# Normalized rows by turning x first and multiplying the inverse deviations in behind, in a two-layer fp32 transformer block on 8 cores

## The chip, the cores and the metric

One Trainium2 chip; the same program runs on 8 cores, each on one of the 8 batch elements (256 tokens of 128 channels, fp32), without any exchange between them. The time is that of the slowest core in microseconds of device time; several executions are made and their median is taken. Engines: TensorE (PE: matmuls; PEld: its weight loads), VectorE (DVE), ScalarE (ACT), GpSimd (POOL), SyncE (SP: DMA issues). Each has its own queue, in order, and they wait for one another by semaphores.

## The reference, cut to what matters

Six residual stages work on x one after the other, and each begins with a layer norm without weights:

```
x = x + 0.5 * ffn(layernorm(x))        # L0: token-shift FFN with sigmoid gate
x = x +       linear(layernorm(x))     # L0: linear attention with retrieval gates
x = x + 0.5 * ffn(layernorm(x))        # the same FFN
x = x + 0.5 * route(layernorm(x))      # L1: windowed attention + routed heavy attention
x = x +       latent(layernorm(x))     # L1: attention with a latent of 32
x = x + 0.5 * route(layernorm(x))      # the same routing stage

layernorm(x) = (x - mean) / sqrt(var + 1e-5)
# route(x): light = local_attn(_ln(x)); s = x . routing_token (two tokens), 50 iterations of
#   a = logk - logsumexp(s + b); b = -relu(s + a)   -> scores, top_k, heavy attention on the picked rows
# linear(x): xn = x * rsqrt(mean(x*x) + 1e-6) * norm_w;  q, k, v, u; running states; m_current = running mean of x
```

The 50 iterations of the router are a fixed point in one number (the level) per routing token: the kernel makes 49 level steps per stage, in two blocks, each step one VectorE operation over two rows of 256 scores with a sum.

## The kernel before, in words

Everything is written by hand, engine by engine, in program order; no scheduler moves anything. x (128 partitions x 2 halves x 128 channels) stays in SBUF through all six stages, and every stage ends with VectorE writing x and raising `x_done`.

The norm is shared. `norm_vector` (L227) on VectorE: statistics of the two halves (`bn_stats` L234, `bn_aggr` L237, semaphore `var`), then a starting value comes from ScalarE (`norm_scalar` L277: logarithm L281, exponential L283, semaphore `root`), a Newton step gives `roots` (L257, L259), and y = (x - mean) * root is written half by half (L265). `extra` asks for a second kind of inverse root, as the linear stage (rms) and the routing stage (layer norm of y, and rms of the picked rows) need: a second Newton step and `scales` (L273), behind y. `turn_y` (L296) on TensorE: `idle` keep-warm matmuls (L289: identity times 256 columns of constants, into a bank that nobody reads), then one or none behind `var`, one or none behind `root`, then the two transposes of y (L304). `copy_y` (L307) on ScalarE copies the turned y from PSUM to `yT` (L309). `pulse` (L294) is the same kind of filler in bf16 with 512 columns. `idle` is 2 for the FFN stages and 5 for the linear, the routing and the latent stage.

What uses the norm first: the FFN projections L322 to L327 (weights mixed by ScalarE, `mix_weights`, between the exponential and the copy of yT in the first stage); in the linear stage the running mean of y (L438), then queries and keys (L442), VectorE's minimum `l_e` (L564), ScalarE's `l_q` and exponentials (L520, L522); in the latent stage L1276 and L1277; in the routing stage the scores of the two routing tokens (L700), which VectorE copies to `r_s` (L1125) and takes the maximum of (L1126), and z = y * scale (L1008), turned (L704) and copied (L1011) for the attention projections (L712).

The routing stage: VectorE sets a base (L1136 to L1138), ScalarE exponentiates the scores (`enter_block`, L976), and the level steps run (L1151): 24 in block 0, 25 in block 1, each waiting for the one before. Between them VectorE does its share of the local attention: the maxima of the scores (`top`, L1112) for pair 0 and 1 ahead of step 9 and 11 of block 0 (`TOP_STEPS`), for pair 2 and 3 around the change of block, and `scale_values` (L1119) at step 3 and 15 of block 1 (`SCALE_AFTER`).

## Time and profile before

| | |
|---|---|
| median of 3 runs | 187.16 us (187.15 to 187.17) |
| the profiled execution | 187.1 us |
| its span, first to last instruction on the slowest core | 185.3 us |
| spans of the eight cores | 184.3 to 185.3 us |
| granted TensorE clock, every core | 1.00 |
| PE busy | 166.8 us (90%) |
| VectorE busy | 123.4 us (67%) |
| ScalarE busy | 76.6 us (41%) |
| GpSimd busy | 21.0 us (11%) |

A large part of what TensorE does is filler (keep-warm matmuls and pulses), so its busy share says little; the waits and the chain say more. Times below are microseconds from the first instruction of the slowest core. Each fp32 matmul appears as two records, so x14 is seven matmuls.

### The profile page before, as it was taken

The numbers are of one execution on the slowest core, as the hardware profiler recorded it, in microseconds if no ns is written. First come the engines' busy times: TensorE is split into PE (matmuls) and PEld (weight loads), VectorE is DVE, ScalarE is ACT, GpSimd is POOL, SyncE is SP. The second block draws the span as 40 slices with busy tenths as digits, with TensorE's granted clock in tenths as the row PEclk, the third lists the DMA queues.
The fourth block names the chain that finished last, engine by engine and source line by source line (L and its number), as shares of the span: only waits on it lengthen the run. The fifth ranks groups of instructions, "written<-read, shape, count | busy, mean of one in ns | idle before, by whom it ended". The sixth has DMA issues, their size and how long they took to land.

```text
span 185.3 us, 3973 instructions; the slowest of 8 cores (184.3 to 185.3 us)
## 1 busy us (share of the span) xinstructions
PE 166.8 (90%) x1566; PEld 107.7 (58%) x1566; DVE 123.4 (67%) x447; ACT 76.6 (41%) x202; POOL 21.0 (11%) x56
## 2 busy tenths in 40 slices
PE   0798988999999999988897999989999999988984
PEld 0596735766475646637575355556665755553852
DVE  0428599847889999954644765311898999995361
ACT  2644630154543555404424535471353436342360
POOL 8030302000001020007001000000000102000600
DMA  6997000000000000000000000000000000000000
GB/s 135 258 319 273 6 4 4 0 0 2 4 0 4 2 0 4 0 0 4 0 0 0 4 2 0 4 0 2 0 0 4 5 0 4 0 2 0 4 0 28
DMA packets 1427, 4.97 MB, mean 27 GB/s; under 512 B 128, under 2 KB 896, under 8 KB 1280
## 3 DMA queue, kind: packets, MB, share of 16 engines
q1 hardware_dynamic: 1264, 4.52, 8.2%
q10 hardware_dynamic: 144, 0.20, 0.6%
q8 instruction: 12, 0.20, 0.4%
q14 instruction: 7, 0.06, 0.1%
HBM read 4.59 MB, written 0.13 MB: 25 GB/s over the span
## 4 chain that ended last, share of the span: by engine, by line
PE 45%; DVE 43%; issue 5%; ACT 3%; DMA 2%; POOL 0%; SPq 0%; DVEq 0%; ACTq 0%
DVE r_part L1151 20%; PE bank L289 7%; PE bank L1317 4%; DVE g_mx L1112 4%; PE bank L712 4%; PE bank L1292 3%; PE bank L294 3%; PE bank L1334 2%; DMA c_sb<-c_dram 2%; PE bank L304 2%; DVE g_oT L1119 1%; DVE a_mx L1443 1%; DVE l_a L594 1%; PE bank L886 1%; PE bank L902 1%
## 5 line engine op out<-in xcount | busy, mean ns | idle before, releaser
L1151 DVE SCALAR_TENSOR_TENSOR r_part<-r_e,r_level,c_sb 2x256 f32<-2x256 f32 x94 | 44.4, 472 | 3.0
L289 PE MATMUL bank<-c_sb 128*128 128x256 f32 x104 | 28.7, 409 | 5.3 <-DMA c_sb<-c_dram 4.9
L289 PEld LDWEIGHTS bank<-c_sb 128*128 128x128 f32 x104 | 19.0, 201 | 9.3 <-DMA c_sb<-c_dram 4.9
L294 PE MATMUL bank<-identb 128*128 128x512 bf16 x78 | 22.7, 381 | 1.6 <-DVE r_part L1151 0.3
L1443 DVE TENSOR_REDUCE a_mx<-bank 128x2 f32<-128x512 f32 x16 | 10.3, 686 | 5.9 <-PE bank L1292 5.9
L294 PEld LDWEIGHTS bank<-identb 128*128 128x128 bf16 x78 | 6.6, 98 | 9.9 <-DVE r_part L1151 4.9
L1387 ACT ACTIVATE wide<-bank 128x512 f32<-128x512 f32 x16 | 8.9, 596 | 6.3 <-PE bank L1321 6.3
L281 ACT ACTIVATE rs_l<-mean_var,c_sb 128x2 f32<-128x2 f32 x6 | 1.8, 296 | 20.7 <-DVE mean_var L237 20.7
L1292 PE MATMUL bank<-a_km,l_a 64*128 64x512 f32 x32 | 9.6, 623 | 0.5 <-DVE a_km L1439 0.5
L1317 PE MATMUL bank<-l_a,a_km 64*128 64x256 f32 x64 | 9.5, 389 | 0.5 <-ACT a_mT L1381 0.5
L1087 POOL TENSOR_TENSOR g_mb<-g_mx,c_sb 128x8 bf16<-128x8 f32 x4 | 1.4, 362 | 70.7 <-DVE g_mx L1112 70.7
L984 ACT ACTIVATE g_p<-bank 128x768 f32<-128x768 f32 x8 | 6.5, 811 | 5.0 <-PE bank L745 5.0
L1112 DVE TENSOR_REDUCE g_mx<-bank 128x4 f32<-128x768 f32 x8 | 7.6, 954 | 0.8 <-PE bank L728 0.6
L1317 PEld LDWEIGHTS bank<-l_a,a_km 64*128 64x128 f32 x64 | 5.2, 186 | 4.9 <-ACT a_mT L1381 1.8
L712 PE MATMUL bank<-g_zT,w_sb 128*128 128x256 f32 x32 | 7.4, 386 | 0.4 <-ACT g_zT L1011 0.4
L712 PEld LDWEIGHTS bank<-g_zT,w_sb 128*128 128x128 f32 x32 | 5.9, 190 | 2.2 <-ACT g_zT L1011 1.4
L739 PE MATMUL bank<-g_q,g_k 64*64 64x192 f32 (+1 forms) x128 | 6.9, 309 | 0.0
L1151 DVE DVE_READ_ACCUMULATOR r_part<-r_e,r_level,c_sb 2x1 f32 x94 | 6.7, 71 | 0.0
L752 PE MATMUL bank<-g_p,g_v 128*32 128x192 f32 x128 | 5.9, 326 | 0.0
L234 DVE BATCH_NORM_STATS2 stats<-x 128x6 f32<-128x128 f32 x12 | 2.9, 285 | 4.3 <-DMA c_sb<-c_dram 4.1
L728 PE MATMUL bank<-g_k,g_q 64*64 64x192 f32 (+1 forms) x128 | 5.7, 305 | 0.0
L309 ACT ACTIVATE yT<-bank 128x256 f32<-128x256 f32 x6 | 2.3, 386 | 7.4 <-PE bank L304 7.4
(291 smaller groups left out, 321.6 us busy)
## 6 DMA issues: line engine op xcount, KB each, us to landing
w_sb<-w_dram SPq DMA_DIRECT2D x1, 2374.5 KB, 16.1
c_sb<-c_dram SPq DMA_DIRECT2D x1, 884.0 KB, 8.3
w_sb<-w_dram SPq DMA_DIRECT2D x1, 385.0 KB, 16.6
w_sb<-w_dram SPq DMA_DIRECT2D x1, 384.5 KB, 8.9
w_sb<-w_dram ACTq DMA_DIRECT2D x1, 193.0 KB, 3.3
c_sb<-c_dram SPq DMA_DIRECT2D x1, 129.0 KB, 3.7
x<-x_dram SPq DMA_DIRECT2D x1, 128.0 KB, 3.5
out_dram<-x SPq DMA_DIRECT2D x1, 128.0 KB, 1.8
```

The lines of the kernel that those rows point to most:

```text
L289: pe.matmul(to[:, 0:T], ident, c_sb[:, 0:T], start=True, stop=True)
L294: pe.matmul(to[:, :], identb[:], identb[:].unsqueeze(1).to_broadcast([P, 4, P]), start=True, stop=True)
L712: ins = pe.matmul(to[:, j * T:(j + 1) * T], w_sb[:, at:at + P], g_zT[:], start=True, stop=True)
L739: pe.matmul(bank[first + j][cells, at:at + hi - lo], g_k[rows, pair, wd * WIN:(wd + 1) * WIN], g_q[rows, pair, lo:hi], start=True, stop=Fa ...
L752: ins = pe.matmul(to[u * E_COLS:(u + 1) * E_COLS, h * WIN:h * WIN + KEYS], stationary(h, u), g_p[:, 2 * s + u // 2, u % 2, h * KEYS:(h + 1 ...
L984: act.activation(g_p[:, pair, :, :], two_banks(TURNED_AT[pair])[:, :, 0:SPAN], ACT.Exp).then_inc(S["p"], 1)
L1112: dve.tensor_reduce(g_mx[:, s, :, :, i].rearrange("p h j -> p j h"), two_banks(SCORES_AT[pair])[:, :, 0:SPAN].rearrange("p j (h k) -> p j ...
L1151: ins = dve.scalar_tensor_tensor(r_part[:], r_e[:, 0:T], level, c("share", ROUTES).to_broadcast([ROUTES, T]), ALU.min, ALU.mult, accum_out ...
L1292: pe.matmul(bank[SCORES_IN[i % len(SCORES_IN)]][:, :], a_f[rows_of(g), 0, h * P:(h + 1) * P], a_km[rows_of(g), 2 * r:2 * r + 2, :], start= ...
L1317: pe.matmul(bank[TURNED_IN[n]][:, s * T:(s + 1) * T], a_km[rows_of(g), 2 * r + s, k * P:(k + 1) * P], a_f[rows_of(g), 0, :], start=True, s ...
L1387: act.activation(a_pT[:, i % PROBS, :, :].rearrange("p s t -> p (s t)"), bank[TURNED_IN[i]][:, :], ACT.Exp)\
L1443: dve.tensor_reduce(a_mx[:, r, h, g, :], bank[SCORES_IN[i % len(SCORES_IN)]].rearrange("p (s k) -> p s k", s=2), AX_X, ALU.max, negate=Tru ...
```

## The change

The norm's result is now made the other way round. x is turned by TensorE (multiplied by the identity) while the statistics run; when they are there, two more matmuls subtract the mean in the same PSUM bank (the mean, spread over the columns, times a negative identity `less_ident`); ScalarE copies the turned, centred x to `xT`. When `roots` is ready, two matmuls spread it over the partitions (`roots` as stationary operand, broadcast, times the identity), and VectorE multiplies `xT` by it into `yT` (`turn`). y itself is written by ScalarE (`normalize`), in the linear and the routing stages alone. The keep-warm matmuls keep their numbers, but stand behind the matmuls that read x, and TensorE waits for `x_done` ahead of these.

The routing scores are taken from `xT` (`early`), copied raw by ScalarE (`r_raw`), and multiplied on two rows; base and `r_z` of block 0 are made at once, and the second Newton step and `scales` follow. In ScalarE's queue the exponential of block 0 stands ahead of z, and that of block 1 ahead of the inverse sums. `TOP_STEPS` goes from (9, 11) to (12, 14), `SCALE_AFTER` from steps 3 and 15 to 4 and 16. In the linear stage queries and keys stand ahead of the running mean, whose copy is split in halves, and `l_m` is summed behind `l_e`.

```diff
-TOP_STEPS = (9, 11)
+TOP_STEPS = (12, 14)
...
             dve.wait_ge(*S("root", 2))
             newton(0, 1)
-            for h in range(HALVES):
-                dve.tensor_scalar(y[:, h, :], x[:, h, :], mean_var[:, h, 0:1], roots[:, 0, h:h + 1],
-                                  ALU.subtract, ALU.mult).then_inc(S["y"], 1)
             if extra:
                 n = len(extra)
+                step.then(dve.scalar_tensor_tensor(mean_root[:], mean_var[:, :, 0], -1.0, roots[:, 0, :], ALU.mult, ALU.mult))
+                S.steps["bias"] = step.sem, step.n
                 dve.tensor_tensor(deviation[:], rs_v[:, 0, :], roots[:, 0, :], ALU.mult)
                 step.then(dve.tensor_scalar(rs_n[:, 1:n + 1, :], rs_v[:, 1:n + 1, :], -0.5, None, ALU.mult))
+            between()
+            if extra:
                 dve.wait_ge(*S("root", 4))
                 newton(1, n)
...
+        def turn(dve, S):
+
+            dve.wait_ge(*S("xT", 1))
+            dve.wait_ge(*S("xT_psum", 2))
+            dve.tensor_tensor(yT_now, xT[:], bank[1][:, 0:T], ALU.mult).then_inc(S["yT"], 1)
...
-        def turn_y(pe, S, idle, late=1):
+        def turn_x(pe, S, idle, late=1, spread=P, early=None):
+            for h in range(HALVES):
+                pe.matmul(bank[0][:, h * P:(h + 1) * P], x[:, h, :], ident, start=h == 0, stop=False, skip_group_check=True)
             keep_warm(pe, bank[7], idle)
             pe.wait_ge(*S("var", 1))
+            pe.wait_ge(mixed, 1)
+            for h in range(HALVES):
+                ins = pe.matmul(bank[0][:, h * P:(h + 1) * P], mean_var[:, h, 0:1].to_broadcast([P, P]), less_ident[:],
+                                start=False, stop=h == HALVES - 1, skip_group_check=True)
+            ins.then_inc(S["xT_psum"], 1)
             keep_warm(pe, bank[7], late)
             pe.wait_ge(*S("root", 2))
             keep_warm(pe, bank[7], late)
-            for h in range(HALVES):
-                pe.wait_ge(*S("y", h + 1))
-                ins = pe.transpose(bank[0][:, h * P:(h + 1) * P], y[:, h, :], ident)
-            ins.then_inc(S["yT_psum"], 1)
-
-        def copy_y(act, S):
-            act.wait_ge(*S("yT_psum", 1))
-            act.activation(yT_now, bank[0][:, 0:T], ACT.Copy).then_inc(S["yT"], 1)
+            if early:
+                pe.wait_ge(*S("xT", 1))
+                early()
+            pe.wait_ge(*S.steps["roots"])
+            for h in range(HALVES):
+                ins = pe.matmul(bank[1][0:spread, h * P:(h + 1) * P], roots[:, 0, h:h + 1].to_broadcast([P, spread]), ident,
+                                start=True, stop=True)
+            ins.then_inc(S["xT_psum"], 1)
+
+        def copy_x(act, S, n):
+            act.wait_ge(*S("xT_psum", 1))
+            act.activation(xT[:], bank[0][:, 0:T], ACT.Copy).then_inc(S["xT"], 1 if n > 1 else 2)
+
+        def normalize(act, S):
+            act.wait_ge(*S.steps["bias"])
+            for h in range(HALVES):
+                ins = act.activation(y[:, h, :], x[:, h, :], ACT.Identity, bias=mean_root[:, h:h + 1], scale=roots[:, 0, h:h + 1])
+            ins.then_inc(S["xT"], 1)
...
-            turn_y(pe, S, 5)
+            pe.wait_ge(*S("x_done", 0))
+            turn_x(pe, S, 5)
+            keep_warm(pe, bank[7], 1)
...
             norm_scalar(act, S, 3)
-            copy_y(act, S)
+            act.wait_ge(*S("s_psum", 1))
+            act.activation(r_raw[:], bank[2][0:ROUTES, 0:T], ACT.Copy).then_inc(S["raw"], 1)
+            normalize(act, S)
+            enter_block(0)
+            act.wait_ge(*S("xT", 2))
...
+            def route_scores():
+                dve.tensor_copy(r_s[:, T:T + 1], c("start", ROUTES))
+                dve.wait_ge(*S("raw", 1))
+                dve.wait_ge(*S("xT_psum", 2))
+                dve.tensor_tensor(r_s[:, 0:T], r_raw[:], bank[1][0:ROUTES, 0:T], ALU.mult).then_inc(S["yT"], 1)
+                dve.wait_ge(*S("yT", 1))
+                step.then(dve.tensor_reduce(r_smax[:], r_s[:, 0:T], AX_X, ALU.max))
+                lower_base(0)
```

`copy_x` is called in `norm_scalar`, between the first exponential and the second logarithm. The `x_done` wait stands in front of `turn_x` in every stage but the first. `turn_x` in the second FFN stage has `idle` 2 and `late` 1, in the first 2 and 0.

On TensorE, from the end of the first FFN stage to queries and keys of the linear stage (L442, now L470). Before:

```order
L289 MATMUL bank<-c_sb 128x256 [waits masks_loaded,lin_loaded]
L289 MATMUL bank<-c_sb 128x256 x4
L289 MATMUL bank<-c_sb 128x256 [waits norm_var]
L289 MATMUL bank<-c_sb 128x256 [waits norm_root]
L304 MATMUL bank<-c_sb,y 128x128 [waits norm_y] x2
L438 MATMUL bank<-y,c_sb 128x256
L442 MATMUL bank<-l_wqk,yT 128x256 [waits norm_yT,weights_normed]
```

And now:

```order
L310 MATMUL bank<-c_sb,x 128x128 [waits norm_x_done,masks_loaded,lin_loaded]
L310 MATMUL bank<-c_sb,x 128x128
L301 MATMUL bank<-c_sb 128x256 x5
L315 MATMUL bank<-less_ident,mean_var 128x128 [waits weights_mixed,norm_var]
L315 MATMUL bank<-less_ident,mean_var 128x128
L301 MATMUL bank<-c_sb 128x256
L301 MATMUL bank<-c_sb 128x256 [waits norm_root]
L326 MATMUL bank<-c_sb,roots 128x128 [waits vector_steps]
L326 MATMUL bank<-c_sb,roots 128x128
L301 MATMUL bank<-c_sb 128x256
L470 MATMUL bank<-l_wqk,yT 128x256 [waits norm_yT,weights_normed]
```

The five keep-warm matmuls had no wait for x and now stand behind one; the matmuls of mean and roots are behind them. (Of queries and keys one of two rows is shown.)

On VectorE, in the routing norm, from what follows the writes of y (before) to the first level step. Before:

```order
L257 SCALAR_TENSOR_TENSOR rs_t<-rs_e,rs_n 128x1 [waits norm_root,vector_steps]
L257 SCALAR_TENSOR_TENSOR rs_t<-rs_e,rs_n 128x1 x3
L259 SCALAR_TENSOR_TENSOR roots<-rs_t,rs_e 128x4 [waits vector_steps]
L273 TENSOR_TENSOR scales<-roots,deviation 128x4 [waits vector_steps]
L1123 COPY r_s<-c_sb 2x1 [waits route_scaled]
L1125 COPY r_s<-bank 2x256 [waits route_s_psum]
L1126 TENSOR_REDUCE r_smax<-bank 2x1
L1136 TENSOR_SCALAR r_base<-r_s,r_smax,c_sb 2x1 [waits vector_steps]
L1137 TENSOR_SCALAR r_z<-r_s,r_base 2x257 [waits vector_steps]
L1138 TENSOR_SCALAR r_base_ln<-r_s,r_smax,c_sb 2x1
L1140 RECIPROCAL h_in<-scales 128x2 [waits vector_steps]
L1151 SCALAR_TENSOR_TENSOR r_part,r_level<-r_e,c_sb 2x256 [waits route_exp]
```

And now:

```order
L1158 COPY r_s<-c_sb 2x1 [waits vector_steps]
L1161 TENSOR_TENSOR r_s<-r_raw,bank 2x256 [waits norm_xT_psum,route_raw]
L1163 TENSOR_REDUCE r_smax<-r_s 2x1 [waits norm_yT]
L1153 TENSOR_SCALAR r_base<-r_s,r_smax,c_sb 2x1 [waits vector_steps]
L1154 TENSOR_SCALAR r_z<-r_s,r_base 2x257 [waits vector_steps]
L1155 TENSOR_SCALAR r_base_ln<-r_s,r_smax,c_sb 2x1
L258 SCALAR_TENSOR_TENSOR rs_t<-rs_e,rs_n 128x1 [waits norm_root,vector_steps]
L258 SCALAR_TENSOR_TENSOR rs_t<-rs_e,rs_n 128x1 x3
L260 SCALAR_TENSOR_TENSOR roots<-rs_t,rs_e 128x4 [waits vector_steps]
L277 TENSOR_TENSOR scales<-roots,deviation 128x4 [waits vector_steps]
L1179 RECIPROCAL h_in<-scales 128x2 [waits route_scaled]
L1190 SCALAR_TENSOR_TENSOR r_part,r_level<-r_e,c_sb 2x256 [waits route_exp]
```

The scores' product, maximum and base have passed the second Newton step and `scales`, which now stand in front of the first level step.

On ScalarE, the first stage's norm. Before:

```order
L283 ACTIVATE rs_e<-rs_l 128x2 [waits norm_root]
L364 ACTIVATE f_rest<-w_sb,c_sb 128x1 [waits ffn_loaded]
L364 ACTIVATE f_rest<-w_sb,c_sb 128x1
L367 ACTIVATE f_w<-w_sb 128x128 [waits scalar_steps]
L368 ACTIVATE f_w<-w_sb,f_rest 128x128
L367 ACTIVATE f_w<-w_sb 128x128
L368 ACTIVATE f_w<-w_sb,f_rest 128x128
L309 ACTIVATE yT<-bank 128x256 [waits norm_yT_psum]
L342 ACT_TABLE_LOAD
```

And now:

```order
L293 ACTIVATE rs_e<-rs_l 128x2 [waits norm_root]
L332 ACTIVATE xT<-bank 128x256 [waits norm_xT_psum]
L392 ACTIVATE f_rest<-w_sb,c_sb 128x1 [waits ffn_loaded]
L392 ACTIVATE f_rest<-w_sb,c_sb 128x1
L395 ACTIVATE f_w<-w_sb 128x128 [waits scalar_steps]
L396 ACTIVATE f_w<-w_sb,f_rest 128x128
L395 ACTIVATE f_w<-w_sb 128x128
L396 ACTIVATE f_w<-w_sb,f_rest 128x128
```

The mixing of the weights now stands behind the copy of the turned x.

## Rows read from the trace of the kernel before

**Rows 1.** The page, part 4: chain that ended last, by engine.

```profile
PE 45%; DVE 43%; issue 5%; ACT 3%; DMA 2%; POOL 0%; SPq 0%; DVEq 0%; ACTq 0%
```

**Rows 2.** Timeline, first routing norm: start, duration, engine, line, operation, [idle before].

```profile
42.91 0.42 DVE L357 SCALAR_TENSOR_TENSOR x<-f_g,x 128x256 f32<-128x256 f32 x1
...
45.26 0.16 DVE L259 SCALAR_TENSOR_TENSOR roots<-rs_t,rs_e 128x2 f32<-128x2 f32 x1
45.45 0.60 DVE L265 TENSOR_SCALAR y<-x,mean_var,roots 128x128 f32<-128x128 f32 x2
...
46.24 0.61 DVE L257 SCALAR_TENSOR_TENSOR rs_t<-rs_e,rs_n 128x1 f32<-128x1 f32 x4
...
46.48 0.39 ACT L309 ACTIVATE yT<-bank 128x256 f32<-128x256 f32 x1 [1.38 <-PE bank L304]
...
47.08 0.16 DVE L273 TENSOR_TENSOR scales<-roots,deviation 128x4 f32<-128x4 f32 x1
...
47.55 0.41 DVE L1125 COPY r_s<-bank 2x256 f32<-2x256 f32 x1
...
49.12 3.72 PE L712 MATMUL bank<-g_zT,w_sb 128*128 128x256 f32 x16 [0.22 <-ACT g_zT L1011]
...
49.45 0.47 DVE L1151 SCALAR_TENSOR_TENSOR r_part<-r_e,c_sb 2x256 f32<-2x256 f32 x1
...
54.39 0.96 DVE L1112 TENSOR_REDUCE g_mx<-bank 128x4 f32<-128x768 f32 x1 [0.32 <-PE bank L728]
```

**Rows 3.** Timeline, latent norm.

```profile
95.64 3.19 PE L289 MATMUL bank<-c_sb 128*128 128x256 f32 x14
95.69 0.61 DVE L1206 SCALAR_TENSOR_TENSOR x<-bank,h_half,x 128x128 f32<-128x128 f32 x2 [0.65 <-PE bank L971]
...
98.87 0.58 PE L304 MATMUL bank<-c_sb,y 128*128 128x128 f32 x2
...
100.02 0.67 PE L1276 MATMUL bank<-yT,a_lkv 128*128 128x256 f32 x2 [0.57 <-ACT yT L309]
```

**Rows 4.** Chain that ended last, in order of time: start, duration, piece.

```profile
9.15 0.85 PE bank L322 x2
...
19.18 0.91 PE bank L445 x8
...
34.86 0.62 DVE x L631 x2
...
39.04 0.70 PE bank L322 x2
...
129.71 3.02 PE bank L289 x14
```

**Rows 5.** Timeline, norm and first work of the linear stage.

```profile
13.98 0.43 DVE L357 SCALAR_TENSOR_TENSOR x<-f_g,x 128x256 f32<-128x256 f32 x1
...
18.08 1.10 PE L442 MATMUL bank<-l_wqk,yT 128*128 128x256 f32 x4
...
18.79 0.92 DVE L564 TENSOR_SCALAR l_e<-bank,scales 128x256 f32<-128x256 f32 x2 [0.28 <-PE bank L442]
...
19.30 0.57 ACT L520 ACTIVATE l_q<-bank,c_sb,scales 128x256 f32<-128x256 f32 x1 [0.94 <-DVE l_e L564]
...
20.52 0.41 ACT L522 ACTIVATE l_e<-l_e 128x256 f32<-128x256 f32 x1
```

**Rows 6.** Timeline, first norm and FFN; slowest core, last row core 7.

```profile
4.91 2.07 PE L289 MATMUL bank<-c_sb 128*128 128x256 f32 x4 [4.91 <-DMA c_sb<-c_dram]
...
6.36 0.46 ACT L364 ACTIVATE f_rest<-w_sb,c_sb 128x1 f32<-128x1 f32 x2
...
7.75 0.39 ACT L368 ACTIVATE f_w<-w_sb,f_rest 128x128 f32<-128x128 f32 x1
...
10.65 0.63 PE L326 MATMUL bank<-f_w,yT 128*128 128x128 f32 x2
...
11.02 0.39 PE L326 MATMUL bank<-f_w,yT 128*128 128x128 f32 x2
```

More of the change, by code:

```diff
@@ L225, in then, with norm_vector @@
                 self.eng.wait_ge(self.sem, self.n)
-        NORM_SEMS = "var:2 root:4 y:2 yT_psum yT x_done"
-        def norm_vector(dve, step, S, extra=()):
+        NORM_SEMS = "var:2 root:4 xT_psum:2 xT:2 yT x_done"
+        def norm_vector(dve, step, S, between, extra=()):
             for h in range(HALVES):
@@ L317, in ffn_tensor @@
         def ffn_tensor(pe, S, idle, late, between=None):
-            turn_y(pe, S, idle, late)
+            turn_x(pe, S, idle, late)
             keep_warm(pe, bank[7], 1)
             pe.wait_ge(*S("yT", 1))
-            pe.wait_ge(mixed, 1)
+            pe.wait_ge(mixed, 2)
             pe.matmul(bank[2][:, 0:T], f_w[:, 2, :], yT_now, start=True, stop=False)
@@ L347, in ffn_vector @@
         def ffn_vector(dve, step, S):
-            norm_vector(dve, step, S)
+            norm_vector(dve, step, S, lambda: turn(dve, S))
             dve.wait_ge(*S("k_psum", 1))
@@ L1434, in latent_vector @@
         def latent_vector(dve, step, S):
-            norm_vector(dve, step, S)
+            norm_vector(dve, step, S, lambda: turn(dve, S))
             dve.wait_ge(*S("q_psum", 1))
```

79 lines of the change are left out of this document (42 added, 37 removed), and 4 rows, old and new, of the table ROUTE_SEMS.

## The prediction

> **What bounds the kernel now.** I read the chain of work that ended last first, then the chain in order of time, then the timelines of the six norms, TensorE and the other engines side by side. TensorE and VectorE share the chain almost evenly [rows 1]: outside the two routing stages it goes from engine to engine, and inside them VectorE works through 49 level steps without a pause. Each norm is a relay: statistics and logarithm and exponential, a Newton step (`roots`), two writes of y, two transposes, a copy by ScalarE, the first projection. I call X the moment at which the residual x is written. In the first routing stage X is 43.33, `roots` is done at 45.42, the y writes end at 46.05, the copy of yT at 46.87 [rows 2]. The reader should notice what TensorE does meanwhile: its keep-warm matmuls (L289, 256 columns of fp32) are issued ahead of X. Seven of them take 3.02 us, 0.43 each [rows 4]; in the latent norm they end at 98.83, just when the first y is there [rows 3]. They cost nothing, but only because five of the seven start before or at X: the fourteen records begin at 95.64 and x is complete only at 96.30 [rows 3].
>
> **What is removed and added.** The relay after `roots` loses the y writes (0.60), the transposes and the ScalarE copy, and gets instead two 128-column matmuls that spread `roots` over the partitions and one VectorE product. A fp32 matmul of 128 columns takes 0.91 / 4 = 0.23 [rows 4], so two are 0.45; the product of 128x256 with PSUM I take at 0.41, the price of a 2x256 copy out of PSUM [rows 2]; every VectorE operation on 256 columns in the rows lies between 0.40 and 0.46. By this relay alone the first projection would start about 0.45 us sooner after `roots`. That is the gain that is offered.
>
> **What TensorE now has to do after X.** Turning x needs x. TensorE waits for `x_done` and only then issues, in this order: two matmuls that turn x (0.45), the keep-warm matmuls, two that subtract the mean (0.45), two late keep-warm ones (0.86), the two with `roots` (0.45). The number of keep-warm matmuls in front of the subtraction is still five, now all behind X: 5 x 0.43 = 2.15. With 0.05 for the wait the `roots` matmuls start at X + 0.05 + 0.45 + 2.15 + 0.45 + 0.86 = X + 3.96 and end near X + 4.5, while `roots` itself is there at X + 2.1 [rows 2]. TensorE, which only bridged time before, becomes the latest in the norm. Behind the keep-warm matmuls are queued the subtraction (ScalarE's copy of xT waits for it, and with it the second logarithm and exponential) and the `roots` matmuls (VectorE waits).
>
> The fourteen keep-warm records of the latent norm run as one block, and the transposes start only behind it [rows 3]; I take matmuls to run in the order in which they stand. In the Trainium skill, TensorE: Matmul & The Clock Gate, opening table, the queue has a partial reorder window that pulls weight loads ahead of matmuls in flight; were the matmuls with `roots` to profit from it as a whole, the time would be that of rival 1, and with weight loads alone it is the forecast.
>
> *Latent norm (X = 96.30).* `roots` matmuls end at 100.8, product until 101.25, first projection 101.3 against 100.02 [rows 3]: **+1.3**. All engines then wait for it, so it counts whole. The earlier bias addition on GpSimd (it now waits for the turned x) is hidden in either order.
>
> *Route norms.* Here the routing matmul (0.43) also stands in front of `roots`: it runs 47.29 to 47.72, `roots` matmuls to 48.3, ScalarE copies the raw rows (0.39, as for yT [rows 2]) by 48.3, and VectorE multiplies at 48.4. Before, the copy of the scores began at 47.55 and the first level step at 49.45, 1.90 later [rows 2]. The product keeps that sequence, adds 0.1 because the maximum now waits for it, and the second Newton step and `scales` (46.24 to 47.24, 1.00 [rows 2]), formerly ahead of it, now stand between. First step: 48.4 + 1.90 + 0.1 + 1.0 = 51.4, that is **+1.95**. The one-operation cost of `mean_root` lies in VectorE's wait. ScalarE's normalizing (two operations, each under the 0.39 of the yT copy) hides while VectorE works.
> `scales` comes at 51.15 instead of 47.24 [rows 2], so z, zT, the projections and the scores come 3.9 later: the first scores are ready at 54.39 + 3.9 = 58.3. Top 0 moves from step 9 to step 12, whose turn is 51.4 + 12 x 0.517 = 57.6 (a step is (54.39 - 49.45 - 0.3) / 9 = 0.517). VectorE waited 0.3 there before [rows 2] and now waits 0.7: **+0.4**. The second top, two steps on, finds its scores ready as before. Later both `scale_values` stand one step later, and the inverse sums give way to the second block's exponential; TensorE and ScalarE arrive about 1.55 us (three steps) later relative to VectorE, which the margins there just allow. I put 0 on it and keep 0.5 per stage for the upper end. Per route norm 2.35; the second is the same code behind the same block of seven keep-warm matmuls [rows 4]: **+4.7** for both.
>
> *Linear norm (X = 14.41).* `roots` matmuls end at 18.9, product 19.35, query and key matmuls at 19.4 instead of 18.08 [rows 5]. `scales` now follows the product (0.75 for a Newton step of two operations, roots and scales), so the first minimum starts near 20.15 instead of 18.79 [rows 5]: 1.35. ScalarE, whose copy of the current mean stood before the critical work, now finds the mean matmul behind query and key: done at 20.85, then half the copy (0.25, of 0.39 for 256 columns) and only then the first `l_q` at 21.1 against 19.30; the other half stands between the two heads' halves, 0.25 more. The last exponential ends near 23.0 against 20.93 [rows 5]: **+2.1**. The VectorE sum for l_m, moved behind, lies in that wait.
>
> *Second FFN norm (X = 35.47).* Only two keep-warm matmuls in front: `roots` matmuls end at 38.75, product 39.2, projection 39.25 against 39.04 [rows 4]: **+0.2**.
>
> *First FFN norm.* ScalarE now copies xT, and waits for it, ahead of mixing the weights. Mixing took 6.36 to 8.14 [rows 6]. TensorE starts at 4.91 [rows 6] at the slow rate, one 256-column matmul per 0.85 [rows 4]: x turned 5.8, two keep-warm 7.5, mean 8.4 with its latency 8.6, xT copied at 9.0, weights mixed at 10.8. The projection starts at 10.8, where its matmul was running at 9.15 [rows 4] and started some 0.2 before: +1.85. Against it: a pair of the 128-column projections takes 0.63 on the slowest core and 0.39 on core 7 at nearly the same time [rows 6], so the six projections (3.4 us at the slow rate, 1.7 at the fast one) may win it back if the rate has risen. The new order gives TensorE unbroken work from 4.9 to 10.1; before, it had two keep-warm matmuls (until 6.98 [rows 6]) and then waited for y. I take the fast rate: x then ends at 14.25, **-0.15**; the other end, slow through the projections, is +1.7.
>
> **Sum.** -0.15 + 2.1 + 0.2 + 1.3 + 4.7 = +8.15; with 0.2 for new semaphore waits +8.4. The profiled run took 187.1 us for a span of 185.3, and its median is 187.16, so no correction: 187.1 + 8.4 = **195.5 us**.
>
> **Rivals.**
> 1. *The keep-warm matmuls don't hold anything up* (the other side: the change does only what its name says). The mechanism: all that sits between X and the `roots` matmuls fits into the 2.1 us before `roots`. Then latent gains 0.5, the second FFN 0.4, the first 0.15; linear still loses 0.2 to the split copy (ScalarE's 0.25 twice, less what starts sooner); in the route norms the product starts at 46.05, the first step at 49.05 (-0.4), and the wait at top 0 gives 0.4 back. Sum -0.9: **186.2 us**. It decides if the work of TensorE between X and `roots` is under 2.1 us; I count 4.0, since five keep-warm matmuls alone are 2.15. For it speaks that top 0 was placed three steps later, as if the steps ran ahead of the scores; but `scales` behind the scores does that by itself, in my count too. Chance 0.10.
> 2. *First stage at the slow rate on the slowest core.* The kernel's time is that of the slowest of eight cores, and the cores differ in when the rate rises [rows 6]. +1.8: **197.3 us**. Chance 0.20.
> 3. *The rate falls in the route norms.* After four pulses (until about 49.0) TensorE waits for z until 51.9, 2.9 us, where before `scales` at 47.24 brought z by 48. A fallen rate would double the eight projections (3.72 us in all [rows 2]) and delay top 0 by 3.7 in each route: +7.4, **203 us**. The trace has no such pause behind its first 13 us; the price is that of the slow rate against the fast one [rows 4, 6]. In the Trainium skill, the same page, Why this matters for your kernels, idle gaps between bursts of matmuls bring the clock back to its lower level; by that rule this rival would hold, if the gap were long enough. Chance 0.08.
> 4. *Same mechanism, terms too large*: the linear stage hides part of its 2.1 and the route norms part of their overlap, 191 to 194. Chance 0.12.
>
> **How the numbers follow.** The forecast, 195.5 (194.0 to 196.8 by itself), has 0.50. 192.5 to 198.5 holds it, rival 2 and half of rival 4, about 0.8. A measurement can tell about 0.2% from no change. Faster by over 0.2%: most of rival 1, 0.08; within 0.2%: 0.02; slower: 0.90.
>
> **What would show it.** In the profile after: in the latent norm the keep-warm matmuls start behind X and the `roots` matmuls end near X + 4.5, not X + 2.7; VectorE's product waits for TensorE; the first level step stands near X + 8.1 in both routes (it was X + 6.1), with 0.7 us of waiting at top 0; the last exponential of the linear stage ends 8.6 us after X, against 6.5; the weights of the first stage are mixed at 10.8. I am wrong if the product follows `roots` within 0.7 us, or if TensorE's matmuls overtake one another.

## The result and the profile after

The changed kernel takes **202.22 us** (median of four executions), the kernel before 187.16: ratio 1.0796, 95% interval 1.076 to 1.0833, so slower by 8%. One of the four took 216.87 us with two cores at a clock of 0.86, as the kernel before also did once (201.04 us); the ratios, and from here on the medians, leave such executions out, which makes the changed kernel's median 202.04. The profiled execution took 202.04 us, with a span of 200.2. The forecast was 195.5 (192.5 to 198.5): the sign and the main mechanism it named were there, but the time lies outside the range.

The page of the changed kernel, its head, part 1 and the clock row of part 2, then the chain by engine, and two groups of part 5:

```profile
span 200.2 us, 4124 instructions; the slowest of 8 cores (196.6 to 200.2 us)
...
PE 175.2 (88%) x1630; PEld 118.0 (59%) x1630; DVE 121.6 (61%) x442; ACT 79.8 (40%) x212; POOL 20.9 (10%) x56
...
PEclk9999999999958999999999999999996999999999
...
PE 60%; DVE 26%; ACT 5%; issue 4%; DMA 2%; POOL 0%; SPq 0%; DVEq 0%; ACTq 0%
...
L739 PE MATMUL bank<-g_zT,w_sb 128*128 128x256 f32 x32 | 11.5, 535 | 0.2 <-ACT g_zT L1042 0.2
...
L1142 DVE TENSOR_REDUCE g_mx<-bank 128x4 f32<-128x768 f32 x8 | 7.6, 954 | 6.3 <-PE bank L755 6.2
```

Two things are to be seen. The chain, which TensorE and VectorE shared evenly [rows 1], is now TensorE's at 60%. And the granted clock has two dips, one in each routing stage: the 32 projections take 535 ns each, and VectorE waits 6.2 us at the scores.

The timeline of the first routing norm of the changed kernel (start, duration, engine, line, operation, idle before), which answers to [rows 2]:

```profile
46.25 0.43 DVE L385 SCALAR_TENSOR_TENSOR x<-f_g,x 128x256 f32<-128x256 f32 x1
...
46.78 0.68 PE L310 MATMUL bank<-c_sb,x 128*128 128x128 f32 x4 [1.09 <-issue]
...
47.30 2.32 PE L301 MATMUL bank<-c_sb 128*128 128x256 f32 x10
48.60 0.16 DVE L260 SCALAR_TENSOR_TENSOR roots<-rs_t,rs_e 128x2 f32<-128x2 f32 x1
...
49.91 1.03 PE L301 MATMUL bank<-c_sb 128*128 128x256 f32 x4
50.10 0.38 ACT L332 ACTIVATE xT<-bank 128x256 f32<-128x256 f32 x1 [2.00 <-PE bank L315]
...
51.30 0.60 PE L326 MATMUL bank<-c_sb,roots 128*2 128x128 f32 x4
...
51.83 1.04 PE L306 MATMUL bank<-identb 128*128 128x512 bf16 x4
52.00 0.41 DVE L1161 TENSOR_TENSOR r_s<-r_raw,bank 2x256 f32<-2x256 f32 x1 [2.59 <-PE bank L326]
...
54.59 0.16 DVE L277 TENSOR_TENSOR scales<-roots,deviation 128x4 f32<-128x4 f32 x1
...
54.87 0.45 DVE L1190 SCALAR_TENSOR_TENSOR r_part<-r_e,c_sb 2x256 f32<-2x256 f32 x1
...
55.59 0.69 PE L731 MATMUL bank<-c_sb,g_z 128*128 128x128 f32 x2 [2.73 <-ACT g_z L1039]
```

x is written at 46.68 (X). TensorE turns it at once and then runs ten keep-warm records (five matmuls) for 2.32 us; `roots`, ready at 48.76, waits for its matmuls until 51.30. VectorE stands idle for 2.59 us. The first level step starts at X + 8.19; before it was X + 6.1. Then TensorE, which has only four pulses, waits 2.73 us for z. On this core its clock has fallen by the time z is there. The same stretch, the projections and the first maximum (top 0) of the first routing stage, on the slowest core (5) and then on core 6:

```profile
50.00:60.00 10.00, 7.27 (x26) 4.32 (x25) 7.42 (x32) 4.10 (x11) 0.00 (x0) 0.75 0.00 0
```

```profile
56.94 6.10 PE L739 MATMUL bank<-g_zT,w_sb 128*128 128x256 f32 x16
...
64.59 0.96 DVE L1142 TENSOR_REDUCE g_mx<-bank 128x4 f32<-128x768 f32 x1 [3.58 <-PE bank L755]
```

```profile
55.65 0.44 PE L731 MATMUL bank<-c_sb,g_z 128*128 128x128 f32 x2 [2.72 <-ACT g_z L1039]
...
56.74 3.72 PE L739 MATMUL bank<-g_zT,w_sb 128*128 128x256 f32 x16 [0.22 <-ACT g_zT L1042]
```

The first fence is the window 50 to 60 us of core 5 (length, busy time of PE, PEld, DVE, ACT and POOL, then the granted clock): 0.75, a mean of the two levels, 1.2 and 2.4 GHz. The third is core 6, with the same pause but no fall in this stage: its sixteen records take 3.72 us, on core 5 they take 6.10, and VectorE waits 3.58 us for the first scores. In the first routing stage the clock falls on five of the eight cores (1 to 5), in the second on all eight (core 5's sixteen records take 5.38 us there, core 6's 4.65).

A table by stage, from the start of the statistics of one norm to that of the next (the last one to the end of the span), on the slowest core unless it says otherwise:

| | first FFN | linear | second FFN | route 1 | latent | route 2 and end |
|---|---|---|---|---|---|---|
| before | 9.45 | 21.07 | 7.86 | 52.96 | 33.88 | 55.1 |
| after | 9.80 | 23.53 | 8.46 | 58.31 (core 6: 55.66) | 35.59 | 59.6 |
| difference | +0.35 | +2.46 | +0.60 | +5.35 (+2.70) | +1.71 | +4.5 |
| forecast | -0.15 | +2.1 | +0.2 | +2.35 | +1.3 | +2.35 |

The linear norm of the changed kernel, its product, first minimum and ScalarE's row, which answer to [rows 5]:

```profile
19.57 0.42 DVE L285 TENSOR_TENSOR yT<-xT,bank 128x256 f32<-128x256 f32 x1 [2.33 <-PE bank L326]
...
20.92 0.88 DVE L591 TENSOR_SCALAR l_e<-bank,scales 128x256 f32<-128x256 f32 x2 [0.28 <-PE bank L470]
...
21.71 0.28 ACT L548 ACTIVATE l_mcur<-bank 128x128 f32<-128x128 f32 x1 [2.07 <-PE bank L472]
21.88 0.56 ACT L550 ACTIVATE l_q<-bank,c_sb,scales 128x256 f32<-128x256 f32 x1
22.33 0.41 ACT L552 ACTIVATE l_e<-l_e 128x256 f32<-128x256 f32 x1
22.64 0.28 ACT L548 ACTIVATE l_mcur<-bank 128x128 f32<-128x128 f32 x1
...
23.25 0.43 ACT L552 ACTIVATE l_e<-l_e 128x256 f32<-128x256 f32 x1
```

And the latent norm, which answers to [rows 3]: keep-warm records and `roots` matmuls behind X (104.97), the product and the first projection.

```profile
105.65 2.32 PE L301 MATMUL bank<-c_sb 128*128 128x256 f32 x10
106.95 0.16 DVE L260 SCALAR_TENSOR_TENSOR roots<-rs_t,rs_e 128x2 f32<-128x2 f32 x1
...
109.12 0.61 PE L326 MATMUL bank<-c_sb,roots 128*128 128x128 f32 x4
...
109.86 0.42 DVE L285 TENSOR_TENSOR yT<-xT,bank 128x256 f32<-128x256 f32 x1 [2.75 <-PE bank L326]
...
110.43 0.67 PE L1317 MATMUL bank<-yT,a_lkv 128*128 128x256 f32 x2 [0.27 <-DVE yT L285]
```

### The profile page after: what moved, and what is told of

It is laid out like the page before. It is cut to its first block, busy times and chain, and to the rows that moved or that the text cites. A ratio compares the mean times of both kernels' runs of the same rounds, so it can differ in the third digit from the quotient of the medians.

```text
span 200.2 us, 4124 instructions; the slowest of 8 cores (196.6 to 200.2 us)
## 1 busy us (share of the span) xinstructions
PE 175.2 (88%) x1630; PEld 118.0 (59%) x1630; DVE 121.6 (61%) x442; ACT 79.8 (40%) x212; POOL 20.9 (10%) x56
## 4 chain that ended last, share of the span: by engine, by line
PE 60%; DVE 26%; ACT 5%; issue 4%; DMA 2%; POOL 0%; SPq 0%; DVEq 0%; ACTq 0%
PE bank L301 11%; DVE r_part L1190 11%; PE bank L739 6%; PE bank L1358 4%; PE bank L1333 3%; PE bank L306 3%; PE bank L310 2%; PE bank L779 2%; DVE g_mx L1142 2%; PE bank L1375 2%; DMA c_sb<-c_dram 2%; PE bank L755 2%; PE bank L766 2%; PE bank L315 2%; DVE a_mx L1483 1%
## 5 line engine op out<-in xcount | busy, mean ns | idle before, releaser
L301 PE MATMUL bank<-c_sb 128*128 128x256 f32 x108 | 30.1, 403 | 0.9 <-DVE l_pqk L603 0.9
L306 PE MATMUL bank<-identb 128*128 128x512 bf16 x78 | 21.5, 387 | 0.3
L310 PE MATMUL bank<-c_sb,x 128*128 128x128 f32 x24 | 4.7, 324 | 8.2 <-DMA c_sb<-c_dram 4.8
L739 PE MATMUL bank<-g_zT,w_sb 128*128 128x256 f32 x32 | 11.5, 535 | 0.2 <-ACT g_zT L1042 0.2
L739 PEld LDWEIGHTS bank<-g_zT,w_sb 128*128 128x128 f32 x32 | 8.8, 283 | 3.3 <-ACT g_zT L1042 1.4
L310 PEld LDWEIGHTS bank<-c_sb,x 128*128 128x128 f32 x24 | 3.5, 212 | 8.9 <-DMA c_sb<-c_dram 4.8
L285 DVE TENSOR_TENSOR yT<-xT,bank 128x256 f32<-128x256 f32 x4 | 1.7, 423 | 9.3 <-PE bank L326 9.3
L332 ACT ACTIVATE xT<-bank 128x256 f32<-128x256 f32 x6 | 2.3, 384 | 11.4 <-PE bank L315 11.4
```

Source lines behind the costliest of these rows:

```text
L301: pe.matmul(to[:, 0:T], ident, c_sb[:, 0:T], start=True, stop=True)
L306: pe.matmul(to[:, :], identb[:], identb[:].unsqueeze(1).to_broadcast([P, 4, P]), start=True, stop=True)
L310: pe.matmul(bank[0][:, h * P:(h + 1) * P], x[:, h, :], ident, start=h == 0, stop=False, skip_group_check=True)
L739: ins = pe.matmul(to[:, j * T:(j + 1) * T], w_sb[:, at:at + P], g_zT[:], start=True, stop=True)
```

## The experiments

The theory after the result has two causes that add up: (A) keep-warm matmuls stand behind x in TensorE's queue, in all the norms, and hold `roots` up; (B) in the routing norms `scales` comes late, TensorE pauses before z, and its rate falls. The rivals are that the wait itself or the new relay costs the time, or that ScalarE's and VectorE's order does. Ratios are to the kernel before, run on the same chip.

### e1: the kernel before, with its keep-warm matmuls behind x

```diff
+            pe.wait_ge(*S("x_done", 0))
             turn_y(pe, S, 5)
```

(in the linear, routing and latent norms)

> The kernel before, with one thing taken from the change: in the linear, the routing and the latent norm TensorE waits for x_done ahead of its five keep-warm matmuls. Nothing else is changed. Theory A (the keep-warm matmuls behind X make TensorE the latest in the norm): seven of them end at X + 3.06 where the first y is there at X + 2.45, so each of the four norms is 0.5 to 0.55 us later; 187.2 + 2.1 = 189.3 us. Rival B (TensorE has room there, the added time of the change comes from its other parts): 187.2 us.

Measured: 188.66 us, ratio 1.0082 (1.0063 to 1.01). The stages grew by 0.52 (linear), 0.31, 0.47 (latent) and about 0.4, where 0.5 to 0.55 each had been expected. So keep-warm matmuls behind x delay the old norm too, though only by about 0.4 each, since the old order needs TensorE only after y.

### e2: 14 pulses before z instead of 4

```diff
-            pulse(pe, bank[7], 4)
+            pulse(pe, bank[7], 14)
```

> The changed kernel with 14 pulses instead of 4 behind the roots matmuls of the routing norm, so that TensorE pauses about 0.6 us for z instead of 2.7. Theory C (the pause brings the granted clock down, and the slow projections keep VectorE waiting at top 0): granted clock 1.00 throughout, the eight projections at 3.7 us instead of 6.1 and 5.4, the wait at top 0 back to 0.7 from 3.6 and 2.6; 202.2 - 4.8 = 197.4 us. Rival D (the clock falls for another reason, such as the pause ahead of x_done, or the lower clock is hidden): 202.2 us, clock below 1 as before.

Measured: 198.09 us, ratio 1.0584 (1.0567 to 1.0601), 4.0 us less than the changed kernel, and the clock is 1.00 on all eight cores in both routing norms. The group of the projections on its page, and its first top 0:

```profile
L739 PE MATMUL bank<-g_zT,w_sb 128*128 128x256 f32 x32 | 7.4, 386 | 0.4 <-ACT g_zT L1042 0.4
```

```profile
56.17 0.44 PE L731 MATMUL bank<-c_sb,g_z 128*128 128x128 f32 x2 [0.57 <-ACT g_z L1039]
...
62.53 0.96 DVE L1142 TENSOR_REDUCE g_mx<-bank 128x4 f32<-128x768 f32 x1 [0.94 <-PE bank L755]
```

Nothing else was changed, z comes no sooner (its transposes start at X + 8.9 in both), and the pause is 0.57 instead of 2.73. The 32 records are back at 386 ns and the wait at top 0 falls from 3.58 to 0.94. Cause B is shown, with its price on the slowest core: 2.65 us in route 1 (58.31 to 55.66) and 1.75 in route 2 (59.6 to 57.85). On the other cores where the clock fell it is less, 1.1 to 1.6 in route 1; the time of the kernel is that of the unluckiest core.

### e3: no keep-warm matmuls behind the turning of x

```diff
-            turn_x(pe, S, 5)
+            turn_x(pe, S, 0)
```

(linear, routing and latent)

> The changed kernel without the five keep-warm matmuls between the turned x and the mean, in the linear, both routing and the latent norm (the late ones stay). Theory A: the mean matmuls go from X + 2.65 to X + 0.9 (they wait for the statistics), everything behind is 1.75 us sooner, four times: 202.2 - 7.0 = 195.2 us, with the clock falling in the pause for z as now; up to 199 if less filler lets the clock fall at more places. Rival B: 202.2 us, as something else holds the norm.

Measured: 195.43 us, ratio 1.0449 (1.0417 to 1.048), 6.6 less than the changed kernel. Linear 21.65 (-1.88), latent 34.26 (-1.33), routes 56.45 (-1.86) and 57.6 (-2.0). (The latent norm loses 0.5 again to GpSimd, see e8 and e9.) Where the clock did not fall in the first routing stage the same is to be seen without its noise: 53.84 on core 4, against 55.66 on core 6 of the changed kernel. Cause A is shown. On the slowest core (7) the clock still fell before z, and VectorE waited 3.55 and 2.45 at the top 0 of the two stages. On cores 1 and 6 it fell earlier, inside the first routing norm. The window 46 to 52 us of core 1, then of core 6:

```profile
46.00:52.00 6.00, 5.11 (x18) 2.68 (x18) 3.00 (x17) 2.52 (x9) 0.00 (x0) 0.72 0.02 4
46.00:52.00 6.00, 4.35 (x16) 1.97 (x15) 3.29 (x17) 2.25 (x7) 0.00 (x0) 0.77 0.00 1
```

Of the rivals, the wait for x itself and the new relay are out: both are still there, and what is left in the linear and the latent stage (21.65 and 34.26 against 21.07 and 33.88) is what e6 and e9 take off, 0.6 and 0.5.

### e4: the keep-warm matmuls ahead of the wait for x

```diff
         def turn_x(pe, S, idle, late=1, spread=P, early=None):
+            keep_warm(pe, bank[7], idle)
+            if S is not F[0]:
+                pe.wait_ge(*S("x_done", 0))
             for h in range(HALVES):
                 pe.matmul(bank[0][:, h * P:(h + 1) * P], x[:, h, :], ident, start=h == 0, stop=False, skip_group_check=True)
-            keep_warm(pe, bank[7], idle)
```

(and the wait in front of `turn_x` taken out in the five stages that had it)

> The changed kernel with the same number of keep-warm matmuls, but those in front now ahead of the wait for x_done, as they stood in the kernel before. Theory A: they start 1.1 us (linear, first routing) and 0.6 us (latent, second routing) ahead of X, so the turned x comes later and the mean sooner, by 1.4, 1.15, 0.7 and 0.7 us: 202.2 - 4.0 = 198.2 us. Rival B: 202.2 us. If the position counts only through the clock (Theory D, the pause ahead of x_done), the clock is 1.00 here and the wait at top 0 is 0.7 us.

Measured: 196.95 us, ratio 1.0527 (1.0505 to 1.0548). Its latent norm:

```profile
100.50 2.32 PE L301 MATMUL bank<-c_sb 128*128 128x256 f32 x10
101.19 0.49 DVE L235 BATCH_NORM_STATS2 stats<-x 128x6 f32<-128x128 f32 x2
...
102.66 0.61 PE L313 MATMUL bank<-c_sb,x 128*128 128x128 f32 x4
```

Latent 34.73, 0.86 less than after and still 0.47 more than with none: issued ahead, five matmuls last until 102.8, while x was there at 101.14. Five are too many in either place. The time is 1.25 us under the 198.2 expected: by stage the norms gained what had been put down (linear 1.38, latent 0.86, route 2 0.8, route 1 1.32 on core 1, where the clock held), but on the slowest core (2) the fall in route 1 cost only 1.3 (55.64 against 54.34 on core 1). The clock fell before z on seven cores in the first routing stage and on six in the second, so an earlier pause in TensorE, at the wait for x, was not what brought it down.

### e5: both edits, e2 and e3

```diff
-            turn_x(pe, S, 5)
+            turn_x(pe, S, 0)
...
-            pulse(pe, bank[7], 4)
+            pulse(pe, bank[7], 14)
```

> The changed kernel with both earlier edits: no keep-warm matmuls behind the turning of x in the linear, routing and latent norms, and 14 pulses instead of 4 ahead of z in the routing norms. Theory (two causes that add up: TensorE's queue behind x, and the rate that falls in the pause before z): the pulses take 4.1 us off as they did alone, so about 191.5 us, ratio 1.024, with the sixteen projections at 3.7 us and both waits at top 0 near 0.9. Rival (without the keep-warm matmuls the steps begin sooner, but the scores stay where they are, so the waits at top 0 keep part of the gain; or the pulses delay z): 193 to 196 us. Rival (the keep-warm matmuls were what held the rate up in the norms): lower granted clock and no gain, 196 us or more.

Measured: 193.65 us, ratio 1.0264 (1.0191 to 1.0337). The number is in the range of the first rival, 2.2 above the sum of both, but not by its mechanism: the waits at top 0 keep nothing back. The windows 44 to 52 us and 52 to 60 us of the slowest core (6), then 44 to 52 of core 0:

```profile
44.00:52.00 8.00, 6.84 (x30) 3.84 (x30) 4.35 (x21) 3.47 (x10) 0.00 (x0) 0.79 0.01 3
52.00:60.00 8.00, 7.21 (x48) 4.87 (x50) 7.04 (x33) 4.24 (x10) 0.00 (x0) 1.00 0.00 0
```

```profile
44.00:52.00 8.00, 6.83 (x35) 3.73 (x36) 6.35 (x33) 3.61 (x13) 0.00 (x0) 1.00 0.01 3
```

The linear and latent stages are as in e3 (21.66, 34.26), and the wait at top 0 is 0.94 or 0.95 on all eight cores in the first routing stage, as in the theory. But on cores 5 and 6 the clock fell *inside* the first routing norm: that stage takes 55.48 on core 6 and 53.84 on core 0, where the clock stayed at 1.00. By stage the two causes add up where the clock holds: in route 1 the changed kernel's 58.31 less 2.65 (e2) and less 1.82 (e3, core 4) is 53.84, as measured on the six cores where the clock held; in route 2 59.6 less 1.75 and 1.82 is 56.03, and 56.01 to 56.13 is measured. Of the 2.2 us by which the whole time misses the sum, 1.64 are the fall inside the norm (55.48 less 53.84); the rest lies outside the stages (in the profiled execution 2.7 us lie around the span, where it was 1.8 for the changed kernel).

Had the keep-warm matmuls prevented this early fall? Without them it came on 4 of 16 cores, two in e3 and two here. With five behind x (the changed kernel, e2, e6, e7, e10) it came on none of 40, the window 46 to 52 us of core 5 of the changed kernel having the clock at 1.00; nor did it on the 24 cores of e4, e8 and e9, which issue five or two ahead of x. So they seem to hold the clock in that norm, and the second rival was partly right. That is a count over single executions, not a test made for it.

### e6: the copy of the current mean behind the exponentials

```diff
-                act.wait_ge(*S("mean", 1))
-                act.activation(l_mcur[:, h, :], bank[6][:, h * D:(h + 1) * D], ACT.Copy)
...
+            act.wait_ge(*S("mean", 1))
+            act.activation(l_mcur[:], bank[6][:, 0:T].rearrange(...), ACT.Copy)
```

(and VectorE's product with it behind the products of the exponentials)

> The changed kernel, where in the linear stage ScalarE's copy of the current mean is one again and stands behind the two heads' minimum and exponential, and VectorE's product with it behind the products of the exponentials. Theory (the copies of the mean stand on ScalarE between roots and the exponentials): the last exponential ends 0.5 us sooner (near 23.2 instead of 23.7), the stage from the linear to the second FFN norm takes 23.0 instead of 23.5 us, about 201.7 us, ratio 0.997 to the changed kernel. Rival (the copies are hidden behind the wait for the scaled minimum): 202.2, the stage 23.5. The rate of TensorE in the routing norms is left as it is, so the whole time may vary by the usual amount for that; the stage's length decides.

Measured: 201.2 us, ratio 1.0677 (1.0631 to 1.0724); the linear stage takes 22.92 us on the slowest core, and within 0.01 of it on the others, against 23.53. That is 0.6, and with e3's 1.88 it is all of the +2.46.

### e7: the weights of the first FFN mixed ahead of xT

```diff
                 if count == 0:
+                    if between:
+                        between()
                     copy_x(act, S, n)
```

> The changed kernel, where ScalarE mixes the weights of the first FFN ahead of copying xT, as in the kernel before. Theory (the order on ScalarE sets when the projections of the first stage begin): the weights are mixed at 8.1, the copy of xT ends at about 9.3, and the first projection begins near 10.0 instead of 10.9; the first stage (from x to x) takes 9.0 to 9.4 us instead of 9.8: about 201.6 us. Rival (TensorE's rate is what sets that stage: the projections then run at the slow rate and give the gain back): 9.8 us or more, 202.2 us.

Measured: 201.09 us, ratio 1.0673 (1.0621 to 1.0725); the first stage takes 9.00 us on the slowest core (9.80 after), and 8.22 to 9.08 over the eight cores, against 9.56 to 9.90. The first projection starts at 10.98, which is 5.16 after that core's statistics (5.82), against 5.99 in the changed kernel. So the order on ScalarE costs that stage 0.8 us on the slowest core; why some cores gained more is open.

### e8: all causes removed together

Two keep-warm matmuls ahead of the wait for x (none in the two FFN norms) and a single one between the subtraction and the `roots` matmuls, instead of two; in the routing norms `scales` ahead of the scores, g_z ahead of the block's entry, 7 pulses before z and 4 behind it, and TOP_STEPS (11, 13); the mean copied late; xT copied between the two halves of mixing in the first stage and ahead of the value weights in the second.

```diff
+            if S is not F[0]:
+                keep_warm(pe, bank[7], idle)      # idle: 2, in F[1] 0
+                pe.wait_ge(*S("x_done", 0))
             for h in range(HALVES):
                 pe.matmul(bank[0][:, h * P:(h + 1) * P], x[:, h, :], ident, ...)
-            keep_warm(pe, bank[7], idle)
...
-            norm_vector(dve, step, S, route_scores, [(1e-5, 0.0), (0.0, 1e-24 / D)])
+            norm_vector(dve, step, S, route_scores, [(1e-5, 0.0), (0.0, 1e-24 / D)], True)
```

(True: the second Newton step and `scales` ahead of `route_scores`)

> The changed kernel with the causes removed together: two keep-warm matmuls ahead of the wait for x (none in the second FFN norm) and a single late one behind it; in the routing norms the second Newton step and the scales ahead of the scores, g_z ahead of the first block's entry on ScalarE, 7 pulses before z and 4 behind, top 0 at step 11; in the linear norm the copy of the mean behind the exponentials; in the first stage the copy of xT between the two halves of mixing, in the second ahead of the value weights. Theory (queue behind x, clock in the pause before z, order on ScalarE and VectorE are all of the loss, and without them the shorter relay gives its gain): first level step 5.6 to 5.9 us after x (6.1 before the change, 8.2 with it), linear stage 20.6 to 21.2, about 184 to 186 us, ratio 0.983 to 0.995 to the kernel before. Rival (the changed relay brings no gain of its own: what is saved behind roots is given back at top 0 or in the linear stage's extra work): 187 to 189 us. Rival (the rate still falls in the pause before z): 189 us or more with the sixteen projections above 5 us.

Measured: 186.32 us, ratio 0.9892 (0.985 to 0.9933): about 1% faster than the kernel before, a small difference but clear of its interval. The kernel before was less steady on that chip (187.24 to 189.82, median 188.2), so the stages are the better measure: 8.79, 21.09, 7.80, 52.33, 34.32 and 54.5, which is 1.5 us less than before in all. Clock 1.0 on all cores. The first routing norm (X = 44.13):

```profile
47.57 0.16 DVE L278 TENSOR_TENSOR scales<-roots,deviation 128x4 f32<-128x4 f32 x1
...
48.82 0.44 PE L735 MATMUL bank<-c_sb,g_z 128*128 128x128 f32 x2
...
49.86 0.47 DVE L1194 SCALAR_TENSOR_TENSOR r_part<-r_e,c_sb 2x256 f32<-2x256 f32 x1
```

The first level step stands at X + 5.7 (6.1 before). One stage is *longer* than before, the latent one, by 0.44. VectorE and GpSimd in it:

```profile
98.05 0.85 DVE L258 SCALAR_TENSOR_TENSOR rs_t<-rs_e,rs_n 128x1 f32<-128x1 f32 x2 [0.52 <-ACT rs_e L296]
...
98.94 0.16 DVE L260 SCALAR_TENSOR_TENSOR roots<-rs_t,rs_e 128x2 f32<-128x2 f32 x1
```

```profile
98.17 0.72 POOL L1467 TENSOR_TENSOR x<-x,a_bias 128x256 f32<-128x256 f32 x1 [10.04 <-issue]
```

The two small Newton instructions take 0.85 us, and end when GpSimd's addition ends (98.89). Elsewhere the same two take 0.35.

### e9: the bias addition behind yT

```diff
-            pool.wait_ge(*S("xT_psum", 1))
+            pool.wait_ge(*S("yT", 1))
```

(in `latent_gpsimd` of e8)

> The combined kernel of the last batch, where GpSimd adds the latent bias to x only once yT is written. There and in the run without keep-warm matmuls GpSimd's addition (0.72 us) began during VectorE's Newton step, and that step's two instructions took 0.85 us instead of 0.35, so roots came 0.5 us late. Theory (the two engines' accesses disturb each other): with the addition moved behind, the two take 0.35 again, roots stand 1.94 us after x, the stage from the latent to the second routing norm takes 33.8 us instead of 34.32, about 0.5 us less in all, ratio near 0.986. Rival (the Newton step was late for another reason, or the addition now delays VectorE elsewhere): 34.3 us, no change.

Measured: 185.35 us, ratio 0.9913 (0.9896 to 0.9929) to 187.04 on that chip. The latent stage is 33.82, and the Newton rows read:

```profile
96.83 0.35 DVE L258 SCALAR_TENSOR_TENSOR rs_t<-rs_e,rs_n 128x1 f32<-128x1 f32 x2 [0.51 <-ACT rs_e L296]
97.21 0.16 DVE L260 SCALAR_TENSOR_TENSOR roots<-rs_t,rs_e 128x2 f32<-128x2 f32 x1
...
98.34 0.42 DVE L288 TENSOR_TENSOR yT<-xT,bank 128x256 f32<-128x256 f32 x1 [0.96 <-PE bank L333]
...
98.91 0.67 PE L1320 MATMUL bank<-yT,a_lkv 128*128 128x256 f32 x2 [0.27 <-DVE yT L288]
```

The stage's 0.50 is shown, by one moved wait. The whole time does not show it separately: the intervals of e8 and e9 overlap.

### e10: the changed kernel, scales ahead of the scores alone

```diff
-            norm_vector(dve, step, S, route_scores, [(1e-5, 0.0), (0.0, 1e-24 / D)])
+            norm_vector(dve, step, S, route_scores, [(1e-5, 0.0), (0.0, 1e-24 / D)], True)
```

(and g_z ahead of `enter_block(0)` on ScalarE; nothing else of e8)

> The changed kernel, where in the routing norms VectorE makes the second Newton step and the scales ahead of the product with the raw scores (in the wait for TensorE's roots matmuls), and ScalarE writes g_z ahead of the first block's exponential. Theory (the pause of 2.7 us ahead of z, and with it the fall of TensorE's rate, comes from scales standing behind the scores): the pause is about 0.5 us, the sixteen projections take 3.7 us, nothing waits at top 0, the first level step stands 0.75 us sooner (x + 7.4): 202.2 - 4.1 for the rate - 2 x 1.7 = 194.7 us, ratio 1.040. Rival (the rate falls whatever stands there, or z is held by something else): 198 us or more.

Measured: 194.65 us, ratio 1.0409 (1.0394 to 1.0424); route 1 takes 53.95. Its rows:

```profile
52.08 0.16 DVE L278 TENSOR_TENSOR scales<-roots,deviation 128x4 f32<-128x4 f32 x1
...
52.35 0.41 DVE L1164 TENSOR_TENSOR r_s<-r_raw,bank 2x256 f32<-2x256 f32 x1
...
54.37 0.47 DVE L1193 SCALAR_TENSOR_TENSOR r_part<-r_e,c_sb 2x256 f32<-2x256 f32 x1
```

`scales` now fits into VectorE's wait for the `roots` matmuls and costs nothing; the first step stands at X + 7.4, z's transposes start 0.56 us behind the pulses, and the clock stays. The pause came from the order on VectorE (in the changed kernel g_z had been waiting for `scales` already), and that reorder in two norms is 7.4 of the 15 us. By stage it is 7.8: 4.4 by the clock, and 3.4 by the steps (the first one 0.79 sooner in route 1) and the wait at top 0, which is gone.

## Why the prediction was wrong

*The main mechanism was right.* Five keep-warm matmuls issued behind x hold up everything behind them; e3 takes them out and gets 6.6 us back. The first level step was forecast at X + 8.1 and is at X + 8.19; `roots` matmuls were to end at X + 4.5 in the latent norm and end at X + 4.76. TensorE's matmuls did not overtake each other, and rival 1 (186.2) fell. One reading in it was wrong: I wrote that five of the seven keep-warm matmuls of the latent norm start before or at X. By the rows it is two, at 95.64 and 96.07 with X = 96.30 [rows 3]. They cost nothing before because the whole block ends at 98.83, just when the first y is there, and not because it starts early; e1 shows how thin that is.

*The step that failed: the fall of the rate stood as rival 3, with a chance of 0.08, and at 0 in the sum.* The pause was forecast as 2.9 us and was 2.73; what it would bring was worked out (3.7 per stage, 203 us). Without the fall the kernel would have been inside the range: e2 measures 198.09. But it was weighed as if it were an alternative to the main mechanism, when it is a consequence of it. Nothing in the trace of before excluded it: that trace has no such pause behind its first 13 us, so it could not say whether one is harmless, and 8% was too little for something untested. Its price measured 2.65 and 1.75 us (e2), less than 3.7, since the sixteen records did not double: they took 6.10 and 5.38 us instead of 3.72, the clock being low for a part of them only. All of it, and 0.25 of slower transposes in route 1, delays top 0. That rival 3's 203 us came so near the measured 202 is luck: its price was 3.0 too high and the other terms 2.4 too small. The rule cited with it (the Trainium skill, TensorE: Matmul & The Clock Gate, Why this matters for your kernels) points the right way here: the clock falls in both stages of core 5 behind a pause of 2.73 us, and only in the second on core 6 behind the same pause.

*The terms of the norms were too small by about 0.35 to 0.4 each*: linear 2.46 (2.1), second FFN 0.60 (0.2), latent 1.71 (1.3), route without the fall 2.70 and 2.75 (2.35), 1.9 us over five norms, where 0.2 had been put down for all new semaphore waits. The latent rows show where it is. The `roots` matmuls end 4.76 after X instead of 4.5 (the five keep-warm matmuls alone take 2.32 instead of 2.15), the product starts 0.13 behind them, and the projection 0.15 behind the product. Each of these hand-overs between engines takes about 0.15 us, and I let each start nearly at the end of the one before.

*The gain that the change offers was overrated too.* I gave the new relay 0.45 us behind `roots`. In e9, where nothing holds it up, from the end of `roots` (97.37) to the end of the product is 1.39 us, and with the 0.15 to the projection 1.54. Before, it was 1.59, from the end of `roots` (98.43) to 100.02 [rows 3]:

```profile
98.27 0.16 DVE L259 SCALAR_TENSOR_TENSOR roots<-rs_t,rs_e 128x2 f32<-128x2 f32 x1
```

The old y writes ran per half with the transposes behind the first half, so only part of their 0.60 was on the path. The latent stage of e9, 33.82, equals that of before, 33.88. What is won is won in the routing stages (52.33 and 54.6 against 52.96 and 55.1) and in the first FFN (8.71 in e9 against 9.45; over the cores 7.85 to 8.80 against 8.56 to 9.51). In the routing norms the likely reason is that the raw scores can be had before `roots`, but no run separates that from the other moves of e8.

*First FFN:* +0.35 instead of -0.15. The terms as written, 1.85 later and 1.7 won back, come to +0.15, so part of the miss is in the sum itself. The fast rate was there (the first pair of projections takes 0.67 at 10.91, against 0.85 in the chain of before [rows 4]), so rival 2 did not occur. The weights were mixed at 10.77 as forecast; e7 shows that this order costs 0.80.

*Linear:* the two halves of the mean's copy cost 0.6 (e6), where the forecast had 0.5; the last exponential ends 9.0 us after X instead of 8.6. *Top 0:* 0.94 of waiting with the clock held (e2) where 0.7 was forecast. *Second FFN:* its two keep-warm matmuls and the order of the copy were removed together in e8 (7.80 instead of 8.46); which of the two it was is open. *GpSimd:* I put the earlier bias addition at nothing "in either order". In the changed kernel it is (it starts at 108.55, when VectorE waits anyway), but only because the keep-warm matmuls delay it; in e3 it starts at 103.44, during the Newton step, and there and in e8 it cost 0.5.

## What to carry to other kernels

A filler matmul is free only while nothing behind it in the queue is ready; moving a wait ahead of it turns it into work on the path, so ask of each what stands behind it. When a reordering moves a producer later, follow the idle time that opens on TensorE, and add the price of a lower clock to the sum instead of setting it beside the sum. A step with a slack consumer can often be put into another engine's wait (here `scales`, worth 7.4 us), and every hand-over between engines wants its own term in the count (here 0.13 to 0.15 us). And before fillers are taken out, look at the clock of every core: with two ahead of x and one behind it the clock held here on all (e8), with none ahead and two late ones it fell in the first routing norm on two of eight (e3).
